# Where one step places a maximum's transposition, a projection and nine copies: a two-layer transformer kernel

### Which function is being tuned?

```python
x = L0_attn_x                                   # (8, 512, 128), float32
xn = layernorm(x)
# layer 0: 16 heads of width 8, binarised weights
att = softmax(einsum('bhtd,bhsd->bhts', q, k) * scale)
y = einsum('bhts,bhsd->bhtd', att, v).reshape(B, T, C)
s = y @ binarize(Wp).T + bp
# mixture of experts: 8 experts, each token to its best 2, and a shared one
g = silu(moe(xn))
x = x + s * g
# layer 1: causal attention with second-order Taylor features (16 heads),
# gated by three cycles of a small coupling network
x = x + attention1(layernorm(x)) * silu(ffn1(layernorm(x)))
```

### Which lines change?

It does three things. The projection of a batch entry goes from the end of step 8 to the end of step 9 (and the reading of it with it). The transposition of a finished group of maxima is issued behind the first reduction of the next group instead of behind the last reduction of its own; the last group's is issued when no more maxima follow. And the steps at which GpSimd issues the five copies that fill the sorted rows with padding and the four that pack the expert weights are changed.

```diff
-        GATHER_AT, TURN_AT, PROJECT_AT, VALUES_AT = (3, 5), 7, 8, 10
+        GATHER_AT, TURN_AT, PROJECT_AT, VALUES_AT = (3, 5), 7, 9, 10
...
-            PAD_STEPS, PACK_STEPS, SORT_STEP = (6, 10, 14, 22, 26), (30, 38, 42, 46), 48 + ROUTE_AT
+            PAD_STEPS, PACK_STEPS, SORT_STEP = (4, 10, 14, 18, 24), (28, 33, 38, 43), 48 + ROUTE_AT
...
             def maxima(m):
                 maximum(m, 0)
+                if m % TT == 0 and m > 0:
+                    turn(m // TT - 1)
                 maximum(m, 1)
-                if m % TT == TT - 1:
-                    turn(m // TT)
...
                 if s + AHEAD < LAST:
                     maxima(s + AHEAD)
+                if s + AHEAD == LAST:
+                    turn(QUADS - 1)
```

### What does the profiler show before the change?

The page is one execution under the profiler, slowest core; times in us unless marked ns, Lnnn a source line. Parts: engine busy times, 40 slices in busy tenths (PEclk is TensorE's granted clock), DMA queues, the critical chain, the costliest instruction groups (busy, mean ns, idle before and its releaser), DMA issues. The chain is left out here.

```text
span 934.1 us, 17824 instructions
## 1 busy us (share of the span) xinstructions
PE 858.0 (92%) x6578; PEld 453.1 (49%) x6578; DVE 643.0 (69%) x949; ACT 628.6 (67%) x1217; POOL 393.3 (42%) x376
## 2 busy tenths in 40 slices
PE   4699999999999999979898897889859999999997
PEld 2334443443333444448787786732224544455454
DVE  6879989998786899703333335877886676766754
ACT  3668888987786889863232222357768778888885
POOL 4103142334452444204555543145566676666500
PEclk9569999998895999989999998989979999999999
DMA  7707535332222000026666635236998999999930
GB/s 237 265 2 251 205 133 172 133 121 94 111 92 109 28 28 29 19 58 194 192 205 195 186 118 182 66 91 96 147 140 92 109 120 117 112 121 122 120 45 24
DMA packets 81337, 113.92 MB, mean 122 GB/s; under 512 B 14466, under 2 KB 58372, under 8 KB 78820
## 3 DMA queue, kind: packets, MB, share of 16 engines
q1 hardware_dynamic: 74084, 94.53, 50.2%
q0 software_dynamic: 6352, 17.86, 5.7%
q10 hardware_dynamic: 816, 0.39, 0.1%
HBM read 55.92 MB, written 33.57 MB: 96 GB/s over the span
## 5 line engine op out<-in xcount | busy, mean ns | idle before, releaser
L1044 DVE TENSOR_REDUCE a_nmax<-quad 128x2 f32<-128x1024 f32 x256 | 301.2, 1217 | 42.0 <-PE quad L623 41.2
L816 ACT ACTIVATE a_probs<-bank 128x512 f32<-128x512 f32 x340 | 192.4, 600 | 30.8 <-PE bank L636 16.8
L1930 ACT ACTIVATE a_late<-quad 128x512 f32<-128x512 f32 x320 | 164.0, 613 | 24.8 <-PE quad L1698 24.6
L653 PE MATMUL av<-a_probs,a_va 128*32 128x256 f32 x2048 | 173.9, 415 | 1.2 <-ACT a_osb L823 1.1
L636 PE MATMUL bank<-q_stack,k_stack 25*128 25x512 f32 x340 | 143.8, 528 | 0.6 <-ACT a_probs L816 0.5
L2091 DVE SCALAR_TENSOR_TENSOR a_late<-a_late,const 128x1024 f32<-128x1024 f32 (+1 forms) x80 | 96.1, 1201 | 70.1 <-ACT a_late L1930 69.9
L623 PE MATMUL quad<-k_stack,q_stack 24*128 24x512 f32 x512 | 139.3, 544 | 4.8 <-DVE a_nmax L1044 2.9
L816 ACT ACTIVATE a_probs<-misc 128x512 f32<-128x512 f32 x172 | 103.2, 600 | 19.3 <-PE bank L636 15.2
L1405 DVE TENSOR_TENSOR m_hid<-m_act,quad 128x512 f32<-128x512 f32 x55 | 37.6, 684 | 85.5 <-PE quad L1334 36.5
L510 POOL DMA_INDIRECT sorted_rows<-x_rows,a_slot x64 | 62.5, 977 | 79.0 <-PE av L653 75.8
L636 PEld LDWEIGHTS bank<-q_stack,k_stack 25*128 25x128 f32 x340 | 56.3, 193 | 80.4 <-issue 47.0
(11 more groups left out here) (321 smaller groups left out, 1385.2 us busy)
## 6 DMA issues: line engine op xcount, KB each, us to landing
spread<-a_parts SPq DMA_DIRECT2D x48, 256.0 KB
q_stack<-a_parts SPq DMA_DIRECT2D x96, 128.0 KB, 6.8
k_stack<-a_parts SPq DMA_DIRECT2D x96, 128.0 KB, 7.2
wu<-packed_weights SPq DMA_DIRECT2D x20, 384.0 KB
m_wu<-packed_weights SPq DMA_DIRECT2D x19, 384.0 KB
q_stack<-spread SPq DMA_DIRECT2D x7, 1024.0 KB
k_stack<-spread SPq DMA_DIRECT2D x7, 1024.0 KB
sorted_rows<-in_shape_constants POOLq DMA_DIRECT2D x5, 1040.0 KB, 6.8
```

Of the source, the lines that this page charges most:

```text
L653: last = pe.matmul(av[STRIP * j:STRIP * (j + 1), at], va[b % 2][:, kt, GH * j + c, :], probs[:, (GH * s + j) % PROBS, at], start=(kt == 0 ...
L816: act.activation(probs[:, (GH * s + j) % PROBS, :], bank_of(n)[:, :], ACT.Exp, scale=scale).then_inc(unit_read, 1)
L1044: dve.tensor_reduce(nmax[quad % 2][:, at:at + 2 * TT:TT], max_pair(n), AX_X, ALU.max, negate=True).then_inc(max_free, 1)
L1930: act.activation(probs[:, (4 * ROUNDS * b + n) % 12, :], quad[:, n % 4, :], ACT.Square, bias=1.0, scale=0.25)\
```

### How long did it take before?

| quantity | value |
|---|---|
| time, median of 3 runs | 929.19 us (923.1 to 936.08) |
| profiled execution, its own time | 936.08 us |
| its span in the trace | 934.1 us, mean granted clock 0.937 |
| TensorE busy over the span | 858.0 us (92%) |
| VectorE busy | 643.0 us (69%) |
| ScalarE busy | 628.6 us (67%) |
| GpSimd busy | 393.3 us (42%) |
| VectorE's reduction of the maxima, line 1044 | 256 of 1217 ns, 301.2 us, 42.0 us idle before them |

### Faster or slower?

The edit cost 0.62% of the run time.

The kernel after takes 929.16 us (median of 20 runs, 921.38 to 934.4); the kernel before, timed beside it in 20 runs, 923.32 us (918.43 to 939.61). The ratio is 1.0062, 95% interval [1.0039, 1.0087]: slower by 5.8 us, a little, but more than the measurement is uncertain. The profiled execution took 926.22 us, its span is 924.3 us at a mean granted clock of 0.957. The profiled execution of before (934.1 us at 0.937) had the half clock for longer, so the two spans are not compared, only steps of the loop at full clock.

What follows compares the result with a forecast made beforehand. VectorE and TensorE were taken to share the bound at full clock, TensorE alone at low clock. Terms of -3 and +4 us gave about +1 us, less what the low clock hides; 928 us predicted, range 919 to 937.

Steps and rivals of the forecast that it cites:

- Moving the projection by one step moves its 0.7 us hole and does not close it: Attention loop: TensorE's 0.70 us wait behind the 1.16 us projection goes along to the new step; no gain was claimed.
- The nearness to the values: Attention loop: the moved projection comes nearer to the values at step 10; no size was given.
- The turns cost up to 4 us: Transpositions of maxima, now among unstarved reductions: about 0.25 us shows at up to 16 of 32, 4 us at most.
- The turns return 2 to 3 us: Transpositions behind the next group's first reduction: at most 1.0 us idle time back, plus reduction overlap, 2 to 3 us.
- so a turn some 2 us later has room, and DMAs that are issued sooner release nothing: Copied maxima and stacked rows: TensorE waits nowhere for them, longest listed wait 0.9 us, so later transpositions and earlier copies change nothing.
- The other side, 918 us: Projection and transposition no longer share a hole: both holes shrink some 0.6 us per batch entry, transpositions cost nothing; 918 us.

### Why the prediction missed the small loss

The main cause of the slowdown is the projection's move from step 8 to step 9. It costs 0.80 us in each of six batch entries and 0.13 us in the last, 5.0 us in all, out of a measured 929.16 against 923.32 us (ratio 1.0062 [1.0039, 1.0087]). In step 9 ScalarE copies the attention outputs ahead of reading the projection, and those outputs come from products that TensorE makes behind the projection. So ScalarE idles 0.83 us, reads the projection late, starts the next exponentials late, and the values of step 10, whose PSUM bank the projection holds, wait 0.77 us. With nothing but the order of ScalarE's two reads turned round, the kernel took 922.45 us, its steps 8 to 10 fell from 9569 to 8734 ns (8765 before the change), and the wait had gone.

The prediction said 928 us, 919 to 937, and that nothing could be measured. The time lies in that range, but the difference is clear of noise, so the forecast of no difference was wrong. That 929.16 is so near to 928 is luck: the prediction started from 929.19 us, the median of three runs, and 20 runs of that kernel give 923.32. Its sum was +1 us, though its figure lies 1.2 us below its start. Step by step:

- **"Moving the projection by one step moves its 0.7 us hole and does not close it".** This step failed, by what it left out: it put the move at nothing, and it cost 5.0 us. It looked at TensorE and VectorE and not at what ScalarE does in the new step. The nearness to the values was named and given no price; with the values one step further away, at step 11, 0.28 of the 0.80 us an entry were returned, and all of it only with ScalarE's order turned round. The Trainium skill, page "PSUM — Partial Sum Buffer", section "Engine vs sequencer instructions", says of ScalarE, VectorE and GpSimd that their "queues are strict FIFO" and that matmuls keep their program order; the trace agrees: the projection was finished at 342.65 us, and its reading started at 343.78, behind a copy of outputs that were not ready before.
- **The turns cost up to 4 us, since they lose their free place in a hole.** Failed. Steps 9 and 13, whose middle now holds a transposition, took 2400 and 2244 ns with it and 2404 and 2242 without. So the extra 0.2 us did not show there, though step 13 is a plain step, whose time the prediction gave to the reductions. Where VectorE makes it up is open.
- **The turns return 2 to 3 us.** The size held, the places did not, so that is in part luck. The 1.0 us of idle time before the transpositions went to 0.0. The loop of layer 0, in the kernel before with nothing but the late transposition, took 339.5 us. With nothing but the projection's move it took 346.6, of which 5.0 are the projection's, so 341.6 without either change: 2.1 us gained. Most of it is in step 15 of entries 3 and 4 (0.45 us each), in step 2 of entries 1 to 4 (some 0.2 us each) and in step 1 of entries 4 to 7 (some 0.1 us each); why it is there is open. One step of that trace was 0.95 us longer than elsewhere, with a wait of 1.1 us for GpSimd; without it the gain would be some 3 us. The timed ratio, 0.9966 [0.9926, 1.0005], neither shows nor excludes such a gain.
- **"so a turn some 2 us later has room, and DMAs that are issued sooner release nothing".** This failed too. Each half is true alone, and the two together are not. The first copy of the expert weights, 1 MB, was issued at 134.77 us, only 0.45 us behind the late transposition, and the four small copies of maxima were still on their way: the scores of step 32 waited 1.87 us for them, and then ran at a clock of 0.50. Steps 31 to 34 took 15.5 us in place of 9.8. With the transposition alone, or the earlier copies alone, there was no wait.
- **The other side, 918 us, by two holes that shrink.** Did not occur: with the late transposition alone step 8 took 3391 ns against 3389, and with the projection moved step 8 lost 1.14 us and step 9 gained 1.50.

The sum as the runs give it: +5.0 us for the projection, -2.1 for the transposition, and +5.0 for the meeting of transposition and weight copy (344.5 us of loop with both, 339.5 with the transposition alone), +7.9 us; the loop of after, 349.3 us, less 341.6 is 7.7. The 341.6 us are worked out; the kernel with the moved copies alone bears them out, with 345.4 us, of which 3.9 went to a half-clock stretch. Each loop is of one trace. So by the traces the meeting costs as much as the projection's move, but the transposition's gain takes a good part of it back. By time, the kernel with the transposition and the copies moved and the projection back at step 8 took 923.36 us, 5.4 below the one with the projection's move alone, and was no slower than the kernel before. The timed difference, 5.8 us (3.6 to 8.0), is less than 7.7. It would fit that the kernel before loses time to the half clock in part of its runs, as its profiled run did, for 44 us between 226 and 308 us (357.9 us of loop). On the two chips of the experiments 26 of its 35 and 11 of its 23 runs had a mean clock of 0.956 or less, with the copies alone 3 of 12, with the projection alone 3 of 12 and with the late transposition alone 1 of 12. How much it was in the 20 timed runs is open.

### What carries over to other kernels?

Before a piece of work is moved by a step, write down for every engine what stands around it in the new step, the readers above all: the cost was on ScalarE, in the order of two reads, though TensorE carried the work that was moved. Where a result and a later product share a bank of a short ring, the reader of the first is on the path of the second. And two changes that each eat slack of the same transfer, one by issuing it later and one by putting a large copy beside it, have to be counted together.

### What did the runs show of the hardware?

Four copies of 2 KB from SyncE's queue were held up by a 1 MB copy from GpSimd's queue that was issued after the first of them: the maxima transposed at 134.32 us let the scores start at 141.26 us, with the DMA engines at a share of 0.72 to 1.05 meanwhile, while in the kernel with the late transposition alone, where that share was 0.02 from 136 to 138 us, the scores waited for nothing. The small copies' packets started from 135.7 to 140.5 us, those of the large copy from 136.3 us on, and those of SyncE's own next copies, 256 KB each, only from 139.3 us; with the late transposition alone the small copies' packets started from 136.3 to 138.1 us. The Trainium skill, page "DMA: Bandwidth & Descriptors", section "Queues, rings and completion order", says that each DMA engine goes round its queues and drains a whole packet of one before it switches; the trace agrees with queues that share the engines, and no run here shows the order of their packets.

Four kernels had the wait for the maxima, of 1.6 to 1.9 us in an otherwise full TensorE: the kernel after, and it with the projection back at step 8, with ScalarE's reads turned round, or with the values at step 11. In all four a stretch at the lower clock began during the wait or within 2 us of its end (after: 0.50 from 142 to 144 us and 0.55 from 144 to 152), and in the kernel after the two together cost 5.7 us in steps 31 to 34. The Trainium skill, page "TensorE: Matmul & The Clock Gate", section "Part 1: The HAM clock gate", says that activity releases the lower clock; the trace agrees in direction: the clock is at full level while TensorE works ahead of the wait, and falls late in it. But the kernel before fell to 0.50 at 226 us as well, with TensorE busy for 3.86 of the 4 us from 224 to 228, and the kernel with the moved copies alone did so at 228 us. So such a wait is not the only way into it. Before (the span, busy time of PE, PEld, DVE, ACT and POOL, then clock, DMA share and GB/s):

```profile
224.00:228.00 4.00, 3.86 (x28) 1.33 (x27) 3.26 (x3) 2.45 (x5) 1.06 (x2) 0.79 0.94 334
228.00:232.00 4.00, 4.00 (x32) 1.19 (x32) 2.99 (x5) 2.28 (x5) 1.48 (x2) 0.50 0.09 33
```
